# Moving weight casts, the last projection's weight loads, and two small pieces of VectorE work in an attention and mixture-of-experts layer

## The diff under test

Casts: heads 3 to 15 issue one expert's cast each (before, even heads up to 12 issued two), three follow the third output projection panel's load, then 3, 2 and 5 behind the next three loads, and the last two stand in front of the shared part's first pieces. The first gathers change order and wait for the casts at the second of them. The last projection's weights (fc2w) are issued behind the last blocks' own gathers, stores and ring loads. In the tables, VectorE writes only the comparison; ScalarE multiplies it by a constant per partition and by eight constants, into a new tile. In the last stage, ScalarE computes the first of the eight products; there are two sum tiles for one and two bf16 tiles for four.

```diff
r_n = sb("r_n", [128, 512], F32, RB + 14208)
     r_cmp = sb("r_cmp", [128, NS * NE], BF16, RB)
     r_A = [sb(f"r_A{i}", [128, 1024], BF16, RB + 2048 * i) for i in range(2)]
-    r_B = [sb(f"r_B{i}", [128, 8 * 2 * NS], BF16, AB + (40960, 120448)[i]) for i in range(2)]
+    r_B = [sb(f"r_B{i}", [128, 8 * NS], BF16, RB + 4096 + 1536 * i) for i in range(2)]
+    r_C = [sb(f"r_C{i}", [128, 8 * 2 * NS], BF16, AB + (40960, 120448)[i]) for i in range(2)]
     r_big = sb("r_big", [128, 1024], F32, RB)
     assert RB + 16256 <= AB + 79488
 
...
     fc2w = [sb(f"fc2w{i}", [128, 8192], BF16, AB + 16384 * i) for i in range(2)]
     yt = [[sb(f"yt{i}_{k}", [128, 1024], F32, AB + (46720, 79488)[i] + 4096 * k)
            for k in range(TOPK)] for i in range(2)]
-    ysum = sb("ysum", [128, 1024], F32, AB + 136832)
+    ysum = [sb(f"ysum{i}", [128, 1024], F32, AB + (136832, 116352)[i]) for i in range(2)]
     ybf = [sb(f"ybf{i}", [128, 1024], BF16, AB + 112256 + 2048 * i) for i in range(NYB)]
     yTe = [sb(f"yTe{i}", [128, 1024], BF16, AB + 140928 + 2048 * i) for i in range(2)]
     junk = sb("junk", [128, 2048], BF16, AB + 40960)
...
         def table(tt):
             if tt == 0:
                 take("pT1", ("tab",))
-            t.wait_ge(s_tab, tt + 1)
+            t.wait_ge(s_tab, 2 * tt + 2)
+            t.wait_ge(s_tabc, 9 * tt + 9)
             for k in range(TOPK):
                 ins = t.matmul(pT1[:, 0:2 * NS], r_A[tt % 2][:, k * 128:(k + 1) * 128],
-                               r_B[tt % 2][:, k * 2 * NS:(k + 1) * 2 * NS],
+                               r_C[tt % 2][:, k * 2 * NS:(k + 1) * 2 * NS],
                                start=(tt == 0 and k == 0),
                                stop=(tt == NQT - 1 and k == TOPK - 1))
             ins.then_inc(full["pT1"] if tt == NQT - 1 else s_tabd, 1)
...
                 s.activation(ysb[l % 2][:, wi * 512:wi * 512 + 512], pwin(b), AF.Copy
                              ).then_inc(done[b], 1)
 
+        def table_values(tt):
+
+            B = r_B[tt % 2][:, 0:NS * TOPK].rearrange("p (k l) -> p k l", k=TOPK)
+            C = r_C[tt % 2][:, 0:2 * NS * TOPK].rearrange("p (k c l) -> p k c l", k=TOPK, c=2)
+            s.wait_ge(s_tab, 2 * tt + 2)
+            if tt == 0:
+                for i in range(2):
+                    s.wait_ge(s_xls[i], 64)
+            if tt >= 2:
+                s.wait_ge(s_tabd, tt - 1)
+            s.activation(C[:, :, 0], B, AF.Copy, scale=cst[:, 320:321]).then_inc(s_tabc, 1)
+            for k in range(TOPK):
+                s.activation(C[:, k, 1], B[:, k], AF.Copy, scale=float(8 * tt + k)
+                             ).then_inc(s_tabc, 1)
+
         for p in range(PIECES0):
             if p % 16 < 8:
                 up_out(p)
+            if PIECES0 - 10 <= p < PIECES0 - 2:
+                table_values(p - (PIECES0 - 10))
+
         def x_out(l):
             b = produced(s, ("X", l))
             if l >= 2:
...
                          AF.Identity, scale=rstd[:, tt:tt + 1], bias=nmr[:, tt:tt + 1]
                          ).then_inc(s_o, 1)
 
+        def first_of_sum(tt):
+            s.wait_ge(s_yt[tt % 2], 128 * (tt // 2 + 1))
+            if tt >= 2:
+                s.wait_ge(s_ybf, tt - 1)
+            s.activation(ysum[tt % 2][:, :], yt[tt % 2][0][:, :], AF.Copy,
+                         scale=cwk[:, 8 * tt:8 * tt + 1]).then_inc(s_y0, 1)
+
+        first_of_sum(0)
+        first_of_sum(1)
         for tt in range(NQT + 1):
             if tt < NQT:
                 y_in(tt)
+            if tt + 2 < NQT:
+                first_of_sum(tt + 2)
             if tt >= 1:
                 squares(tt - 1)
                 out_norm(tt - 1)
...
         step(v.scalar_tensor_tensor(row64, b64, -128.0, row64, ALU.mult, ALU.add))
         for tt in range(NQT):
             A = r_A[tt % 2][:, :].rearrange("p (k j) -> p k j", k=TOPK)
-            B = r_B[tt % 2][:, 0:2 * NS * TOPK].rearrange("p (k c l) -> p k c l", k=TOPK, c=2)
+            B = r_B[tt % 2][:, 0:NS * TOPK].rearrange("p (k l) -> p k l", k=TOPK)
             h8 = slice(8 * tt, 8 * tt + 8)
-            if tt == 0:
-                for i in range(2):
-                    v.wait_ge(s_xls[i], 64)
             if tt >= 2:
                 v.wait_ge(s_tabd, tt - 1)
-            step(v.tensor_tensor(A, each(row64[:, h8], 128), over(io, TOPK), ALU.is_equal))
-            step(v.tensor_tensor(B[:, :, 1], each(b64[:, h8], NS), over(blk, TOPK),
-                                 ALU.is_equal))
-            step(v.tensor_scalar(B[:, :, 0], B[:, :, 1], p1c, None, ALU.mult))
-            v.tensor_tensor(B[:, :, 1], B[:, :, 1], each(cc[:, h8], NS), ALU.mult
+                v.wait_ge(s_tabc, 9 * (tt - 1))
+            v.tensor_tensor(A, each(row64[:, h8], 128), over(io, TOPK), ALU.is_equal
+                            ).then_inc(s_tab, 1)
+            v.tensor_tensor(B, each(b64[:, h8], NS), over(blk, TOPK), ALU.is_equal
                             ).then_inc(s_tab, 1)
             dn_out(v, PIECES0 - 10 + tt, 0)
             dn_out(v, PIECES0 - 10 + tt, 1)
...
 
         def combine(tt, k):
             w = cwk[:, 8 * tt + k:8 * tt + k + 1]
-            if k == 0:
+            ys = ysum[tt % 2]
+            if k == 1:
                 v.wait_ge(s_yt[tt % 2], 128 * (tt // 2 + 1))
-                if tt >= 1:
-                    v.wait_ge(s_ybf, tt)
-                v.tensor_scalar(ysum[:, :], yt[tt % 2][0][:, :], w, None, ALU.mult
-                                ).then_inc(s_sum, 1)
-                return
-            v.wait_ge(s_sum, 7 * tt + k)
+                v.wait_ge(s_y0, tt + 1)
+            else:
+                v.wait_ge(s_sum, 6 * tt + k - 1)
             if k < TOPK - 1:
-                v.scalar_tensor_tensor(ysum[:, :], yt[tt % 2][k][:, :], w, ysum[:, :],
+                v.scalar_tensor_tensor(ys[:, :], yt[tt % 2][k][:, :], w, ys[:, :],
                                        ALU.mult, ALU.add).then_inc(s_sum, 1)
                 return
             if tt >= NYB:
                 produced(v, ("yT", tt - NYB))
-            v.scalar_tensor_tensor(ybf[tt % NYB][:, :], yt[tt % 2][k][:, :], w, ysum[:, :],
+            v.scalar_tensor_tensor(ybf[tt % NYB][:, :], yt[tt % 2][k][:, :], w, ys[:, :],
                                    ALU.mult, ALU.add).then_inc(s_ybf, 1)
 
         def last_add(tt):
...
                             ).then_inc(s_st, 1)
 
         for tt in range(2):
-            for k in range(TOPK):
+            for k in range(1, TOPK):
                 combine(tt, k)
         for tt in range(NQT):
             last_add(tt)
             if tt + 2 < NQT:
-                for k in range(TOPK):
+                for k in range(1, TOPK):
                     combine(tt + 2, k)
 
     def gpsimd_prog(g):
...
                 if pr >= 2:
                     produced(g, ("v", pr - 2, 4))
                 g.dma_start(wvp[pr % 2][:, :], d_wv[pr]).then_inc(s_wv[pr % 2], 16)
-            for _ in range(2 if h % 2 == 0 and 2 <= h <= 12 else 1 if h >= 2 else 0):
+            for _ in range(2 if h == 2 else 1 if h > 2 else 0):
                 precast(ne)
                 ne += 1
         produced(g, ("q", NH - 1, 1))
...
             ne += 1
         produced(g, ("av", NG // 4 - 1))
         g.dma_start(wop[2][:, :], d_wo[2]).then_inc(s_wo[2], 16)
-        for _ in range(2):
+        for _ in range(3):
             precast(ne)
             ne += 1
         for i in range(3):
...
             else:
                 produced(g, ("wo", i, 7))
                 g.dma_start(fc1w[i - 1][:, :], d_fc1[i - 1]).then_inc(s_fc1[i - 1], 16)
-            for _ in range((2, 0, 6)[i]):
-                if ne < NE:
+            for _ in range((3, 2, 5)[i]):
+                if ne < NE - 2:
                     precast(ne)
                     ne += 1
 
...
         load_unit(2)
         for i in range(NXS):
             g.memset(xst[i][:, :], 0.0).then_inc(s_xz, 1)
-        g.wait_ge(s_pre, 32 * NE)
+        for e in range(NE - 2, NE):
+            precast(e)
         for p in range(1, PIECES0, 2):
             piece_done(g, p)
             load_unit((p + 5) // 2)
             if p == 1:
                 g.wait_ge(s_widx, 1)
-            if p in (1, 5):
+                load_w2(0)
+            if p == 3:
+                g.wait_ge(s_pre, 32 * NE)
+            if p in (3, 5):
                 load_w1(p // 4)
-            if p == 3:
-                load_w2(0)
         for i in range(2):
             g.wait_ge(s_xls[i], 64)
         g.wait_ge(s_xz, NXS)
...
             if l + 2 < NS:
                 produced(g, ("m1", l, 1))
                 load_w1(l + 2)
-            if l == NS - 2:
-                produced(g, ("m1", l, 1))
-                g.dma_start(fc2w[1][:, :], d_fc2[:, 8192:16384]).then_inc(s_fc2[1], 16)
-            if l == NS - 1:
-                produced(g, ("m1", l, 1))
-                g.dma_start(fc2w[0][:, :], d_fc2[:, 0:8192]).then_inc(s_fc2[0], 16)
```

(21 more changed lines are left out.)

## The computation

```python
# attention: 16 heads of 128, window of 128 tokens plus the first 16
q = x @ Wq; kv = x @ Wkv; k = kv @ Wk; v = kv @ Wv
x = layernorm(x + softmax(mask(q @ k.T * scale)) @ v @ Wo)
# experts: 8 of 32 per token, latent width 1024
topi, w = choose(sigmoid(x @ gate_w.T) + bias)      # groups, then top 8
x_lat = x @ fc1_w.T
y_lat = sum over the 8: w * (relu(x_lat @ w1[e].T)**2 @ w2[e].T)
routed = y_lat @ fc2_w.T
shared = relu(x @ shared_up_w.T)**2 @ shared_down_w.T
x = layernorm(x + shared + routed)
```

## The kernel as it stood

| | before |
|---|---|
| time, median of 3 | 2062.74 us (2062.01 to 2076.32) |
| profiled execution: time / span of the slowest core | 2086.69 us / 2084.8 us |
| spans of the eight cores | 2020.5 to 2084.8 us |
| granted clock of the cores | 0.953 to 0.962 |
| TensorE busy | 1833.8 us (88%) |
| VectorE / ScalarE busy | 527.1 us (25%) / 847.3 us (41%) |
| chain that ended last, by engine | PE 65%, DMA 27%, DVE 3%, issue 3%, ACT 2% |

### Profiler output for the unedited kernel

The page is one execution under the profiler, slowest core; times in us unless marked ns, Lnnn a source line. Parts: engine busy times, 40 slices in busy tenths (PEclk is TensorE's granted clock), DMA queues, the critical chain, the costliest instruction groups (busy, mean ns, idle before and its releaser), DMA issues.

```text
span 2084.8 us, 30795 instructions; the slowest of 8 cores (2020.5 to 2084.8 us)
## 1 busy us (share of the span) xinstructions
PE 1833.8 (88%) x10408; PEld 924.8 (44%) x10408; DVE 527.1 (25%) x1210; ACT 847.3 (41%) x1458; POOL 586.9 (28%) x671
## 2 busy tenths in 40 slices
PE   5977888899997798999988988998989989996586
PEld 2544455445743344444433443443535434443232
DVE  0333344434266401200210021001100210110396
ACT  0543454304411264455434543553445445542144
POOL 1110111101011243444433443443434444431000
PEclk9998999899999899999999999999999999998799
DMA  9799999699939349699798887899689698879995
GB/s 154 105 168 172 121 122 119 103 130 144 115 77 180 76 104 201 147 180 199 171 206 189 187 177 151 185 206 202 131 150 215 142 207 196 159 173 168 290 338 217
DMA packets 104004, 347.89 MB, mean 167 GB/s; under 512 B 42024, under 2 KB 45480, under 8 KB 88112
## 3 DMA queue, kind: packets, MB, share of 16 engines
q0 software_dynamic: 89392, 292.26, 77.1%
q1 hardware_dynamic: 14464, 53.66, 7.9%
HBM read 972.08 MB, written 93.85 MB: 511 GB/s over the span
## 4 chain that ended last, share of the span: by engine, by line
PE 65%; DMA 27%; DVE 3%; issue 3%; ACT 2%; POOL 0%; SPq 0%; DVEq 0%; ACTq 0%; POOLq 0%
DMA w2s<-w,widx 16%; PE pB L629 14%; PE pA L607 12%; PE pC L513 8%; PE pC L527 6%; DMA wkh<-wk 6%; PE pA L454 5%; PE pA L356 4%; PE pA L496 3%; DMA x0b<-xkv 2%; PE pT L595 2%; DVE ysum L1198 1%; PE pT L617 1%; PE pT L476 1%; PE pA L363 1%
## 5 line engine op out<-in xcount | busy, mean ns | idle before, releaser
L629 PE MATMUL pB<-w2s,hT 128*128 128x512 bf16 x1520 | 372.2, 402 | 90.8 <-DMA w2s<-w,widx 90.8
L904 DVE TENSOR_TENSOR acc<-acc,pC 128x512 f32<-128x512 f32 x224 | 153.4, 687 | 1069.8 <-PE pC L527 1069.5
L607 PE MATMUL pA<-w1s,xT 128*128 128x512 bf16 x1520 | 345.6, 381 | 5.7 <-DMA w1s<-w,widx 4.0
L629 PEld LDWEIGHTS pB<-w2s,hT 128*128 128x128 bf16 x1520 | 154.0, 102 | 297.3 <-issue 139.8
L839 ACT ACTIVATE ysb<-pB 128x512 f32<-128x512 f32 x190 | 113.5, 597 | 396.3 <-PE pB L629 396.3
L513 PE MATMUL pC<-x1b,ring 128*128 128x512 bf16 x1024 | 239.9, 382 | 7.7 <-DMA ring<-up 7.6
L527 PE MATMUL pC<-ring,interb 128*128 128x512 bf16 x896 | 215.5, 384 | 19.8 <-DVE acc L904 18.2
L607 PEld LDWEIGHTS pA<-w1s,xT 128*128 128x128 bf16 x1520 | 148.8, 98 | 187.6 <-issue 10.6
L1292 POOL DMA_INDIRECT w2s<-w,widx x95 | 94.7, 997 | 435.8 <-ACT ysb L839 398.9
L827 ACT ACTIVATE pA<-pA 128x512 f32<-128x512 f32 x190 | 110.6, 582 | 179.3 <-PE pA L607 178.9
L513 PEld LDWEIGHTS pC<-x1b,ring 128*128 128x128 bf16 x1024 | 96.8, 99 | 109.1 <-issue 12.7
(11 more groups left out here) (219 smaller groups left out, 1966.5 us busy)
## 6 DMA issues: line engine op xcount, KB each, us to landing
w1b<-w POOLq DMA_DIRECT2D x64, 512.0 KB, 36.2
yt<-yr SPq DMA_DIRECT2D x64, 512.0 KB, 11.8
ring<-up POOLq DMA_DIRECT2D x32, 512.0 KB, 13.6
ring<-dn POOLq DMA_DIRECT2D x31, 512.0 KB, 13.7
wqh<-wq POOLq DMA_DIRECT2D x16, 512.0 KB, 19.1
acc<-xo SPq DMA_DIRECT2D x1, 8192.0 KB, 74.4
wop<-wo POOLq DMA_DIRECT2D x4, 2048.0 KB, 35.6
y<-acc SPq DMA_DIRECT2D x8, 1024.0 KB, 12.4
```

What stands on the lines that cost most here:

```text
L607: ins = t.matmul(pwin(b), xT[l % 2][:, k * 128:(k + 1) * 128], w1s[c][:, k * 1024 + wi * 512:k * 1024 + wi * 512 + 512], start=(k == 0), s ...
L629: ins = t.matmul(pwin(b), hT[:, k * 128:(k + 1) * 128], w2s[c][:, k * 1024 + wi * 512:k * 1024 + wi * 512 + 512], start=(k == 0), stop=(k ...
L904: v.tensor_tensor(acc[:, o:o + 512], acc[:, o:o + 512], pwin(b), ALU.add).then_inc(done[b], 1)
```

## Timing with the edit

Faster: a run takes 0.63% less time than it did.

| | before | after |
|---|---|---|
| time, median of 21 runs each | 2083.86 us (2060.33 to 2162.55) | 2065.28 us (2052.93 to 2265.0) |
| ratio of the times, after to before | | 0.9937, 95% interval 0.9909 to 0.9965 |
| profiled execution: time / span | 2086.69 / 2084.8 us | 2057.75 / 2056.2 us |
| spans of the eight cores | 2020.5 to 2084.8 us | 2002.0 to 2056.2 us |

What follows compares the result with a forecast made beforehand. The kernel was taken as bound by TensorE in most of its length and by loads where weights outrun the DMA engines. 25 + 9 + 5 + 3 = 42 us saved gave 2021 us, 8 times in 10 between 1998 and 2046.

Steps and rivals of the forecast that it cites:

- Casts out of the heads: Heads: five of twenty casts taken out free 40 us of DMA time, leaving matmuls to bind; 25 us saved.
- the casts go behind the heads, where the output projection waits for no load: Behind the heads: moved casts find room there, two in the shared part's first blocks, at DMA shares down to 0.3.
- Tables: Table stage: VectorE drops two operations per token tile, 1.5 us with waits, eight times, 12 us; 9 us counted.
- The first product on ScalarE: Last stage, where VectorE sets the beat: moving the product shortens a tile by at most 0.9 us, seven times; 5 us.
- the wait for rows: End of the kernel: ScalarE, waiting for rows of the tile after next ahead of its squares, delays the end.
- the way to a slower kernel: Moved casts hold up output and latent projection weights, and ScalarE's wait for rows delays the end: 2070 us; slower, chance 0.05.
- The last weights behind the gathers: Last blocks: queueing the last projection's weights later lets the last expert's weights land sooner; 3 us.
- the same bytes have to pass: Last blocks, DMA share 1.02: the same bytes must still pass before the end; given beside the 3 us gain.

## Afterwards

### Why the prediction was wrong

The forecast was 42 us; the measured gain is 0.6%, some 13 us. The forecast range ended at 2046 us, and the kernel took 2065. The main cause of the shortfall: the casts taken out of the heads shorten the heads by 24 to 35 us, but most of it is waited for again before the first expert block; of 24 us in the heads, 6 were left there. With the new order of casts and loads alone, the kernel gained nothing (ratio 1.0018). What gain there is comes mostly from moving the table values from VectorE to ScalarE: alone it took 9.5 us off the mean of the cores (ratio 0.9946).

**Casts out of the heads, forecast 25 us.** The mechanism in the heads was right. TensorE reached the output projection at 367 us instead of 391 to 402, and the DMA share there fell from 1.02 to 0.81. The step that failed came behind it: that "the casts go behind the heads, where the output projection waits for no load". It waits for none in the changed kernel's trace (and for 5.1 and 5.4 us in two others with the same casts behind the heads), but the DMA engines have no room there. Their share was 1.01 from 400 to 545 us in the kernel before already, and from then on they idled only between about 580 and 620 us (shares of 0.39 and 0.25). When everything starts 35 us earlier and three casts more follow there, the engines are at 1.00 from 350 to 580 us, and the two last casts go into the gap that was left, ahead of ring loads and gathers. The queue on GpSimd after the change, core 5 (start, length, what was idle before):

```profile
587.57 2.06 POOL L1267 DMA_DIRECT2D w1b<-w  x4
591.58 0.55 POOL L1338 DMA_DIRECT2D ring<-up  x1 [1.95 <-issue]
...
608.52 1.04 POOL L1319 DMA_INDIRECT w1s<-w1b,widx  x1 [10.77 <-DMA w1b<-w]
...
621.30 0.58 POOL L1338 DMA_DIRECT2D ring<-dn  x1 [7.30 <-PE pC L516]
```

Four cast transfers (two experts' casts) stand in front of the fourth ring load at 591.58 us. TensorE waits 8.0 us for it. The first gather of cast weights waits 10.77 us for the casts, and the ring load issued at 621.30 us, behind three sets of weights, is the one of which the chain shows 32.58 us to landing. With the two late casts moved forward, TensorE waited 15.9 us for the first ring load instead, and the gain stayed as it was. With five casts left out, the stretch from the end of fc1 to the first expert matmul fell from 103.7 to 88.9 us. With all casts put back, the first expert matmul came only 6 us later, from heads that were 24 us longer. From the first matmul of the output projection to the first expert matmul, the changed kernel took 321.0 us, 303.2 with all casts put back, 326.9 with the two late casts moved forward and 307.0 with five casts left out. Leaving the five out recovers 14 of the 18 us, moving the two none: so the bytes are the cause and not the place of the last two, and what the heads no longer wait for is waited for before the blocks. (These are means of one trace each, not all from one chip.)

The Trainium skill ("DMA: Bandwidth & Descriptors", "Two DMAs through the same engine are not ordered") says that within one queue of one DMA engine the descriptors start in order. The trace agrees: the ring load behind four casts took from 591.58 to 611.4 us, and with five casts left out, these among them, TensorE didn't wait for it.

**Tables, forecast 9 us.** Right: 9.5 us with this part alone. With the two products on ScalarE, TensorE's waits for VectorE in the table stage fell from 18.2 to 7.7 us on core 5, and the stage from 52.8 to 41.5 us; a wait of 3.7 us for ScalarE in front of the first table is new, and the forecast didn't have it.

**The first product on ScalarE, forecast 5 us.** The loop did speed up: from the first fc2 matmul to the last into pA it took 98.4 us instead of 102.8. But ScalarE now computes the products of tiles 0 and 1 before it copies the first tile's transposed sums, and the second tile's rows haven't landed: it was idle 11.93 us, and TensorE's wait for the copies rose from 11.0 to 16.7 us. Two of its eight waits grew: 3.85 us at the first tile, and 4.98 us at the third, where ScalarE had waited 9.11 us for the fourth tile's rows ahead of its squares. From the last matmul of the shared part's first matrix to the first fc2 matmul the mean went from 20.8 to 24.1 us. 4.4 gained, 3.3 lost, about 1 us left. The prediction had the wait for rows, but only as part of the way to a slower kernel.

**The last weights behind the gathers, forecast 3 us.** The reason given, that the same bytes have to pass, was right, and should have made it zero. It is a loss of about 5 us: with the old order put back into the changed kernel, the stretch from the last matmul with a first expert matrix to the first fc2 matmul fell from 81.6 to 76.6 us, and the kernel had the lowest ratio of the four kernels tried on its chip (0.9902). In the change, the last gathers' wait fell by 12.2 us and that for the shared part's last up weights rose by 13.0.

The sum as measured: tables 9.5 gained, first product 1 gained, order 5 lost, and the casts about nothing by themselves and 6 to 7 beside the faster tables, where 25 were expected; some 12 us, against 13 by the ratio. The parts come from two chips, and all but the first from single traces, so a few us of this agreement can be luck.

One more step was mis-sized: the rows of the kernel before came from an execution with long heads. The old placement took 391 us to the output projection on one chip and 402 on another, the new one 366 to 369 on both (one trace each). What the whole change gains on the chip with the longer heads isn't shown.

### What to carry to other kernels

Moving transfers out of a stage that waits for them gains only if the DMA engines have idle time between there and the next wait for a load; add up the free share of the stretches that will take them before counting the gain. Here 0.07 of 230 us were free, some 16 us, for three casts of some 8 us each (an estimate: 1 MB at the 121 GB/s of the heads), and two more stood directly in front of a load that is waited for. When an in-order engine takes over work that waits for a load, put that work behind what others wait for. Where the DMA share is 1.0 up to the end, a new order of the same bytes moves the wait, and may cost.

### What the runs showed of the hardware that was not expected

- With the same queue of loads and casts the heads took 391 us on one chip and 402 on another, the DMA engines being at 1.02 on both; with the share at 0.77 to 0.86 the two chips agreed (366 to 369 us). The kernel before differed by 19 us between the chips in the mean of the cores (2038.4 and 2057.3 us).
- ScalarE's eight products of 128x95 bf16 took 266 ns each, yet the eight together only 1.46 us, since they overlap; the 760 columns at once took 0.94 us.
- The product of 128x1024 f32 with a column scale took 1.15 us on ScalarE and had taken 0.75 us on VectorE, where the multiply with add takes 1.28 us.
